# Four graph layers on eight cores: key bias packed with the key weights, four filling products, graph 3's adjacency divided ahead of its last product, and new orders on every engine

### Which function is being tuned?

```python
def _L0_gnn_ref(x, adj, Wq_w, Wq_b, Wk_w, Wk_b, Wv_w, Wv_b):
    query = jnp.einsum('bnd,od->bno', x, Wq_w) + Wq_b
    keyt = jnp.einsum('bnd,od->bno', x, Wk_w) + Wk_b
    value = jnp.einsum('bnd,od->bno', x, Wv_w) + Wv_b
    weight = adj * jnp.exp(jnp.einsum('bqd,bkd->bqk', query, keyt))
    weight = weight / jnp.sum(weight, axis=2, keepdims=True)
    return jnp.einsum('bqk,bkd->bqd', weight, value)

def _L3_gnn_ref(x, adj, W):
    deg = jnp.sum(adj, axis=-1, keepdims=True)
    agg = jnp.einsum('bij,bjf->bif', adj, x) / jnp.maximum(deg, EPS)
    cat = jnp.concatenate([x, agg], axis=2)
    return jax.nn.relu(jnp.einsum('bnf,of->bno', cat, W))

x = _layernorm(x + _L0_gnn_ref(...))   # attention weighted by the adjacency
x = _layernorm(x + _L1_gnn_ref(...))   # two steps of a learned transition matrix
x = _layernorm(x + _L2_gnn_ref(...))   # hypergraph convolution, 256 -> 512 -> 256
x = _layernorm(x + _L3_gnn_ref(...))   # own part and neighbours' part, divided by the degree
```

### Which lines change?

- The key bias comes as a column of the key weights' transfer; the transfer of the small columns (`cols`), which stood first in the queue, stands behind the four `xT` loads, and `fold_biases` and `bias_product` wait for it no more. `WvT` lands in another buffer (`w_bc[3]`).
- Four float32 products of ones (`fill`) stand between `fold_biases` and `v:0`; nothing reads them.
- For graph 3 alone the reciprocal degree is transposed and spread over the partitions (`arow`: two transposes on TensorE, a copy on ScalarE), and GpSimd multiplies the adjacency by it (`aN`) before it is split. Own part and neighbours' part of graph 3 then add up in one PSUM accumulation, the first half of nodes (`ya:3`, `ag:3`) and then the second (`ag_end`, now with its own part); `own:3` and the multiply-add of VectorE fall away for this graph.
- The step lists of all four compute engines are laid anew.

```diff
+FILL = 4
+SCALED = 3
 PE_ORDER = """
-    warm_up:0 fold_score:0 fold_biases:0 v:01 t:0 v:2 sT:0 t:1 v:3 t:2 sT:1 pv:0 t:3 gram:0 sT:2 fold_layer1:0 pv:1
-    drow:0 sT:3 x1T:0 gram:1 pv:2 y2:0 drow:1 siT:0 gram:2 x1T:1 pv:3 y10:0 drow:2 y2:1 x1T:2 sum_layer2:0 siT:1
-    z1:0 y2:2 gram:3 siT:2 y10:1 drow:3 z2:0 x1T:3 spread_layer2:0 y10:2 z1:1 y2:3 z1:2 siT:3 uT:0 z2:1 y10:3 z2:2
-    z1:3 h:0 uT:1 z2:3 h:1 uT:2 y:0 h:2 uT:3 y:1 h:3 u2:0 y:23 x3T:0 u2:1 yb:0 ya:0 u2:2 ag:0 x3T:1 u2:3 yb:1 x3T:2
-    ya:1 yb:2 x3T:3 ag:1 ya:2 yb:3 ag:2 ya:3 ag:3 ag_end:0
+    warm_up:0 fold_score:0 fold_biases:0 fill:0 v:01 t:0 v:2 sT:0 v:3 t:12 sT:1 pv:0 sT:2 gram:0 t:3 pv:1 drow:0
+    fold_layer1:0 x1T:0 gram:1 sT:3 pv:2 y2:0 gram:2 siT:0 drow:1 pv:3 x1T:1 y10:0 drow:2 sum_layer2:0 z1:0 x1T:2
+    y2:1 gram:3 siT:1 y2:2 z2:0 drow:3 siT:2 spread_layer2:0 y10:1 x1T:3 y10:2 y2:3 z1:1 siT:3 z1:2 uT:0 z2:1 y10:3
+    z2:2 z1:3 h:0 uT:1 arow:3 z2:3 h:1 uT:2 y:0 h:2 uT:3 y:1 h:3 u2:0 y:23 x3T:0 u2:1 yb:0 ya:0 u2:2 ag:0 x3T:1 u2:3
+    yb:1 x3T:2 ya:1 yb:2 x3T:3 ag:1 ya:2 yb:3 ag:2 ya:3 ag:3 ag_end:0
 """
...
 ACT_ORDER = """
-    xT_hi:0 value_hi:0 score_hi:0 xT_hi:12 v_hi:01 t_hi:0 xT_hi:3 HTb:0 eT:0 v_hi:2 t_hi:1 pT_hi:0 layer1_hi:0
...
+    xT_hi:0 value_hi:0 xT_hi:1 score_hi:0 xT_hi:2 v_hi:0 t_hi:0 v_hi:1 xT_hi:3 v_hi:2 eT:0 layer1_hi:0 pT_hi:0
...
 DVE_ORDER = """
-    start:0 layer1_aw:0 bias_product:0 value_lo:0 score_col:0 score_cols:0 score_lo:0 v_lo:0 HT:01 binv:01 t_lo:0
...
+    start:0 bias_product:0 value_lo:0 score_col:0 score_lo:0 score_cols:0 v_lo:0 HT:0 layer1_aw:0 binv:0 HT:1 binv:1
...
 POOL_ORDER = """
...
+    r_lo:1 u_lo:3 yf_lo:0 norm2:1 r_lo:23 norm3:0 norm2:2 yf_lo:1 norm2:3 aT_lo:0 yf_lo:2 norm3:1 aN:3 yf_lo:3
+    norm3:2 aT_lo:1 norm3:3 aT_lo:2 norm4:01 aT_lo:3 norm4:23 norm4_end:0
...
+        st_wkb = stage[0][:, 0:DT * DY].rearrange("p (k n) -> p k n", n=DY)
+        st_wk, bk_col = st_wkb[:, :, 0:D], st_wkb[:, :, D]
+        st_vT = w_bc[3][:, :, :]
...
-            packed("ld_cols", cols[:, 0:LOADED], "cols")
-            packed("ld_score", flat(st_wk), "Wkey")
+            packed("ld_score", flat(st_wkb), "Wkeyb")
             packed("ld_score", flat(st_wqb), "Wqb")
             load(xT, "xT", 0, ld_xT)
             packed("ld_value", flat(st_vT), "WvT")
             load(xT, "xT", 1, ld_xT)
             load(xT, "xT", 2, ld_xT)
+            load(xT, "xT", 3, ld_xT)
+            packed("ld_cols", cols[:, 0:LOADED], "cols")
             load(adj, "adjT", 0, ld_A)
-            load(xT, "xT", 3, ld_xT)
...
+            def aN(g):
+
+                pool.wait_ge(s["T"], g + 1)
+                pool.wait_ge(s["arow"], g - SCALED + 1)
+                pool.tensor_tensor(adjT[g][:, :, :], adjT[g][:, :, :], w_bc[g][:, 1:2, :].to_broadcast([P, NT, N]),
+                                   ALU.mult).then_inc(s["aN"], 1)
+
...
+            def arow(g):
+                act.wait_ge(s["arow_ps"], g - SCALED + 1)
+                act.activation(w_bc[g][:, 1, :], bank(g, 1)[:, 0], ACT.Copy).then_inc(s["arow"], 1)
+
...
                 act.wait_ge(s["y_ps"], g + 1)
                 act.wait_ge(ld_A[g], DMA)
+                if g >= SCALED:
+                    act.wait_ge(s["aN"], g - SCALED + 1)
                 high_part(edge[g][:, 0], adjT[g][:, :, :], "aT_hi")
...
             def bias_product(_):
 
                 dve.wait_ge(w["ld_score"], DMA * 2)
-                dve.wait_ge(w["ld_cols"], DMA)
                 dve.tensor_tensor(dots[:, 0:2], bq_col, bk_col, ALU.mult).then_inc(dve_own, own("bq_bk"))
...
-            def last_layer(g, tiles_, summed, ready):
-
-                near = bank(summed, 1)
-                dve.wait_ge(s["own"], g + 1)
+            def last_layer(g, tiles_, b, ready):
+
                 dve.wait_ge(s["ag_ps"], ready)
+                if g < SCALED:
+                    dve.wait_ge(s["own"], g + 1)
+                    for t in tiles_:
+                        dve.scalar_tensor_tensor(bank(g, 1)[:, t], bank(g, 1)[:, t], rinv3[g][:, t:t + 1], R3[g][:, t, :],
+                                                 ALU.mult, ALU.add).then_inc(dve_own, own("zs4", t))
                 for t in tiles_:
-                    dve.scalar_tensor_tensor(near[:, t], near[:, t], rinv3[g][:, t:t + 1], R3[g][:, t, :],
-                                             ALU.mult, ALU.add).then_inc(dve_own, own("zs4", t))
-                for t in tiles_:
-                    settled("zs4", t)
-                    dve.scalar_tensor_tensor(R3[g][:, t, :], near[:, t], 0.0, X3[g][:, t, :], ALU.max, ALU.add)\
+                    if g < SCALED:
+                        settled("zs4", t)
+                    dve.scalar_tensor_tensor(R3[g][:, t, :], bank(g, b)[:, t], 0.0, X3[g][:, t, :], ALU.max, ALU.add)\
                         .then_inc(dve_own, own("z4", t))
...
             def z4(g):
-                last_layer(g, (0, 1) if g < G - 1 else (0,), g, g + 1)
+                last_layer(g, (0, 1) if g < G - 1 else (0,), 1 if g < SCALED else 0, g + 1)
 
             def z4_end(_):
-                last_layer(G - 1, (1,), 0, G + 1)
+                last_layer(G - 1, (1,), 1, G + 1)
 
...
+            def fill(_):
+
+                for _ in range(FILL):
+                    pe.matmul(ps[1][:, 1, 0:P], ones[:, :], ones[:, :], start=True, stop=True)
+
             def fold_biases(_):
 
                 pe.wait_ge(w["ld_score"], DMA * 2)
-                pe.wait_ge(w["ld_cols"], DMA)
                 for d in range(DT):
                     plain(mm_qk_col[:, d:d + 1], lambda k: st_wq[:, k, tl(d)], lambda k: bk_col[:, k:k + 1], DT)
...
+            def arow(g):
+                pe.wait_ge(s["adeg"], g + 1)
+                pe.wait_ge(s["w1"], g + 1)
+                for j in range(NT):
+                    last = pe.transpose(bank(g, 1)[:, 0, tl(j)], rinv3[g][:, j:j + 1].to_broadcast([P, P]), ident[:, :])
+                last.then_inc(s["arow_ps"], 1)
+
...
                 if g == 0:
                     pe.wait_ge(w["w2_mid"], 1)
+                if g >= SCALED:
+                    pe.wait_ge(s["arow"], g - SCALED + 1)
                 pe.wait_ge(s["u_hi"], g + 1)
...
-            def own_part(g):
-
-                outs = halves(g, 0)
+            def own_part(g, outs, alone):
+
                 for n, (j, out) in enumerate(outs):
                     for k in range(DT):
                         for m, (a, b) in enumerate(((0, 0), (0, 1), (1, 0))):
-                            last = pe.matmul(out, feat[g][:, a, k, tl(j)], w3[b][:, k, :], start=(n == 0 and k == 0 and m == 0),
-                                             stop=(n == 1 and k == DT - 1 and m == 2))
+                            last = pe.matmul(out, feat[g][:, a, k, tl(j)], w3[b][:, k, :],
+                                             start=(n == 0 and k == 0 and m == 0),
+                                             stop=(alone and n == len(outs) - 1 and k == DT - 1 and m == 2))
                 return last
 
             def neighbours_part(g, outs):
+                for n, (i, out) in enumerate(outs):
+                    last = product(out, lambda k, a: edge[g][:, a, k, tl(i)], lambda k, b: val[g][:, b, k, 0:D], NT)
+                return last
+
+            def neighbours_onto(g, outs):
                 lhs, rhs = lambda i, k, a: edge[g][:, a, k, tl(i)], lambda i, k, b: val[g][:, b, k, 0:D]
+                pe.wait_ge(s["yb_hi"], g + 1)
                 pe.wait_ge(s["aT_lo"], g + 1)
+                for i, out in outs:
+                    for k in range(NT):
+                        for a, b in EARLY["rhs"]:
+                            pe.matmul(out, lhs(i, k, a), rhs(i, k, b), start=False, stop=False)
                 pe.wait_ge(s["yb_lo"], g + 1)
+                a, b = LATE["rhs"]
                 for n, (i, out) in enumerate(outs):
-                    last = product(out, lambda k, a: lhs(i, k, a), lambda k, b: rhs(i, k, b), NT)
+                    for k in range(NT):
+                        last = pe.matmul(out, lhs(i, k, a), rhs(i, k, b), start=False,
+                                         stop=(n == len(outs) - 1 and k == NT - 1))
                 return last
+
+            def last_layer(g):
+
+                return halves(g, 0) if g < G - 1 else halves(g, 0)[0:1]
 
             def ya(g):
                 pe.wait_ge(w["w3_lo"], 1)
                 pe.wait_ge(s["x3T_lo"], g + 1)
-                own_part(g).then_inc(s["ya_ps"], 1)
+                if g < SCALED:
+                    own_part(g, last_layer(g), True).then_inc(s["ya_ps"], 1)
+                else:
+                    own_part(g, last_layer(g), False)
 
             def ag(g):
-                neighbours_part(g, halves(g, 1) if g < G - 1 else halves(g, 1)[0:1]).then_inc(s["ag_ps"], 1)
+                if g < SCALED:
+                    pe.wait_ge(s["aT_lo"], g + 1)
+                    pe.wait_ge(s["yb_lo"], g + 1)
```

(69 more changed lines are left out.)

6 lines of the change are left out of this document (3 added, 3 removed).

### What did one profiled run look like?

One profiled execution on the slowest core, in us unless ns is written; L12 is line 12 of the kernel. 1 busy time (PEld: TensorE's weight loads), 2 busy tenths in 40 slices (PEclk: granted clock), 3 DMA queues, 4 the chain that ended last, 5 costly groups with the idle time before them and its releaser, 6 DMA issues.

```text
span 138.2 us, 2829 instructions; the slowest of 8 cores (136.2 to 138.2 us)
## 1 busy us (share of the span) xinstructions
PE 126.7 (92%) x978; PEld 122.6 (89%) x978; DVE 103.2 (75%) x341; ACT 95.1 (69%) x200; POOL 87.4 (63%) x116
## 2 busy tenths in 40 slices
...
GB/s 86 203 309 301 320 320 357 300 53 2 5 2 0 0 5 151 1 0 0 7 0 0 0 0 5 0 0 2 5 0 0 0 5 0 2 0 81 0 149 79
DMA packets 5342, 9.50 MB, mean 69 GB/s; under 512 B 720, under 2 KB 2128, under 8 KB 5328
## 3 DMA queue, kind: packets, MB, share of 16 engines
...
...
## 4 chain that ended last, share of the span: by engine, by line
PE 73%; DVE 6%; issue 6%; DMA 4%; POOL 4%; ACT 2%; SPq 1%; POOLq 0%; DVEq 0%; ACTq 0%
PE ps L959 32%; PE ps L966 16%; PE ps L947 12%; DMA rest<-in_WvT 4%; PE ps L1237 3%; PE ps L1107 3%; POOL feat L309 2%; PE ps L972 2%; PE ps L1100 1%; PE ps L1095 1%; DVE wk_lo L680 1%; ACT wk_hi L436 1%; DVE ps L905 1%; PE ps L1205 1%; POOL wide L349 1%
## 5 line engine op out<-in xcount | busy, mean ns | idle before, releaser
L315 POOL TENSOR_TENSOR sm<-sm,minus_half 128x2 f32<-128x2 f32 (+1 forms) x16 | 10.9, 684 | 11.8 <-DVE sm L718 11.1
L309 POOL TENSOR_TENSOR feat<-rest,feat 128x512 fp32r<-128x512 f32 x12 | 15.5, 1295 | 2.9 <-ACT feat L416 2.9
L309 POOL TENSOR_TENSOR feat<-wide,feat 128x512 fp32r<-128x512 f32 x4 | 5.1, 1281 | 12.8 <-ACT feat L416 12.8
L721 DVE TENSOR_TENSOR val<-ps,val 128x512 fp32r<-128x512 f32 x12 | 8.2, 686 | 3.6 <-ACT val L416 3.6
L947 PE MATMUL ps<-wk_hi,feat 128*128 128x512 f32 x32 | 10.9, 401 | 0.0
L959 PE MATMUL ps<-val,edge 128*128 128x258 f32 x64 | 9.2, 286 | 0.0
L416 ACT ACTIVATE feat<-rest 128x512 fp32r<-128x512 f32 x12 | 7.4, 626 | 2.6 <-DVE rest L810 2.5
L416 ACT ACTIVATE val<-ps 128x512 fp32r<-128x512 f32 x12 | 7.2, 599 | 2.8 <-PE ps L966 2.8
L959 PE MATMUL ps<-feat,edge 128*128 128x256 f32 x64 | 9.1, 285 | 0.0
L558 ACT ACTIVATE wide<-ps,cols 128x256 f32<-128x256 f32 x16 | 6.2, 471 | 3.4 <-PE ps L966 3.4
L959 PEld LDWEIGHTS ps<-val,edge 128*128 128x128 f32 x64 | 8.2, 189 | 0.3 <-issue 0.2
...
## 6 DMA issues: line engine op xcount, KB each, us to landing
...
```

The lines of the kernel that those rows point to most:

```text
L309: pool.tensor_tensor(lo, full, hi.bitcast(F32), ALU.subtract).then_inc(s[done], 1)
L315: pool.tensor_tensor(rstd[g][:, ts], veps[g][:, ts], minus_half[:, ts], ALU.pow).then_inc(s["rs"], 1)
L721: dve.tensor_tensor(lo, full, hi.bitcast(F32), ALU.subtract).then_inc(s[done], 1)
```

### How long did it take before?

| | |
|---|---|
| time, median of 3 | 140.96 us (139.34 to 141.74) |
| the profiled execution's own time | 139.98 us |
| its span on the slowest core (core 6) | 138.2 us; the eight cores 136.2 to 138.2 us |
| TensorE products busy | 126.7 us, 92% of the span |
| VectorE, ScalarE, GpSimd busy | 103.2, 95.1, 87.4 us (75%, 69%, 63%) |
| chain that ended last | 73% in TensorE, 6% VectorE, 4% DMA, 4% GpSimd |
| mean granted TensorE clock, by core | 0.974 to 0.995 |

### What was predicted before the run?

TensorE, busy 111.19 of 112 us from 20 to 132 us, was taken as the bound; start 1.4 + end 0.8 = 2.2 us off 140.96 us gave 138.7 us; expected 138.6 us, 8 in 10 within 136.8 to 140.6 us.

### What happened to the run time?

New time over old: 1.041, so slower.

| | before | after |
|---|---|---|
| time, median of 4 | 140.64 us (139.34 to 141.74) | 146.09 us (145.58 to 146.22) |
| ratio to before | | 1.041, 95% interval 1.033 to 1.049 |
| span of the profiled execution, eight cores | 136.2 to 138.2 us | 140.8 to 144.3 us |
| TensorE products busy, slowest core | 126.7 us | 131.5 us |
| VectorE busy, slowest core | 103.2 us in 341 instructions | 109.9 us in 339 instructions |

The kernel became 4% slower; 1.6% faster was forecast.

A forecast was written before the change was run, and what follows sets the result against it.

The forecast's parts named there:

- the new step lists count for nothing: TensorE from 20 to 132 us: relaying the lists can win at most the idle 0.8 us; nothing credited.
- The start: Ahead of TensorE's full stretch: weights land sooner and slow cores keep the clock; 0.4 + 1.4 - 0.4 = 1.4 us gain.
- the small transfer that no longer stands first: Start of the queue: without issuing the small columns first, the weights land about 0.4 us sooner.
- a clock that does not fall: TensorE from 10 to 14 us: slow cores keep full clock, twelve more products, worth about 1.4 us.
- full engines give back: Behind the start: nearly full VectorE and ScalarE give back some of the gain, counted as 0.4 us.
- The four filling products: TensorE before the first value product: four fills of 0.4 us just cover the 1.64 us idle time, keeping the clock.
- The end: Behind TensorE's full stretch, graph 3: 1.0 us leaves VectorE's chain, transposes cost 0.2 us; net gain 0.8 us.
- Two multiply-adds: End of the kernel: operations of 0.49 and 0.48 us leave VectorE's serial chain, 1.0 us gained.
- two transposes: Extra TensorE work for graph 3, counted in the end's net gain as a cost of 0.2 us.
- The other side: Misplaced ScalarE or VectorE step, or late fill: new waits of 3 us or more, 142 us; over 2% slower 0.05.

### Why was the prediction wrong?

**The step that failed: that the new step lists count for nothing.** The prediction took TensorE's busy share of 111.19 of 112 us as proof that it bounds the kernel, concluded that new lists could win at most 0.8 us there, and counted zero for them, with no term for what they could cost. A full engine shows how little can be won, and says nothing of how much can be lost. The engines that feed TensorE were nearly full as well, ScalarE busy 11.4 and VectorE 10.1 to 10.8 of the 12 us from 20 to 32 us. With the four old lists and all else of the change the kernel took 137.4 and 138.2 us, 0.983 of before (0.972 to 0.993); with the new lists it took 146.09 us, 1.041 of before (1.033 to 1.049). The new lists cost 8 us, and they are the whole of the loss: TensorE, which had waited for nothing over 0.2 us in that stretch, waited 1.8 us for VectorE at one step on every core and up to 1.8 us for ScalarE just before.

**The main cause that was found within the lists: they set VectorE's and GpSimd's SBUF work side by side, and the two exclude each other.** The low parts of layer 1's weights, three operations on VectorE, took 1.90 us before, while GpSimd was idle, and 4.07 us after, while GpSimd was at work beside them; in the new lists they stand ahead of a low part that TensorE needs next. One added wait that keeps GpSimd idle until they are done, all lists left as they are, brought them back to 1.89 us and the time from 146.09 to 142.58 us, the ratio from 1.041 (1.033 to 1.049) to 1.014 (1.003 to 1.024). That is 3.5 us of the 8 us, shown by an edit that does this alone. The Trainium skill, page "SBUF — State Buffer", section "SBUF: two separate sides", describes a port pair that VectorE and GpSimd lock in turn for a whole instruction, VectorE in operations with two SBUF inputs or in its two-port mode; by that rule the three should wait for GpSimd's operations to end, and the trace agrees: one took 0.69 us and two took 1.77 us, 1.1 us longer, beside two GpSimd operations, of which the second took 1.73 us, where it had been 1.30 us.

**What the gap did to the clock.** On the slowest core TensorE stood still for 1.3 and 1.8 us ahead of graph 1's scores, and the granted clock was 0.56 from 26 to 32 us, 20 products of 0.22 us where a core that kept 1.00 ran 44 of 0.12 us. From 20 to 32 us seven of eight cores had a mean of 0.72 to 0.87, before it was 1.00 on all eight; with GpSimd held off it was 1.00 again on seven. So the 3.5 us seem to hold two parts, the longer operations and the clock. No run took them apart; an estimate comes from the one core that had kept its clock, whose span went from 140.8 to 139.6 us with GpSimd held off, where the slowest core's went from 144.3 to 141.4 us: some 1.2 us at full clock, the rest by the clock. The prediction had priced the clock at the start, where the change mends it, and not at a place where the change might break it. The page "TensorE: Matmul & The Clock Gate" of the Trainium skill, section "What's actually happening", says that the throttled state is the default and activity releases it; the traces agree at the start before and behind this gap after. Idle time did not always bring the clock down: one core kept 1.00 with a wait of 1.8 us, and one with GpSimd held off kept it with 2.3 us.

**The remaining 4.7 us are not settled.** With GpSimd held off and with all lists old, one and the same core had spans of 139.6 and 134.8 us. About 3 of these 4.8 us are waits of TensorE that the old lists do not have: 1.0 us for graph 0's residual and 1.6 us at four more places, all for VectorE, and 0.7 us for ScalarE at graph 1's scores. That last one is a second cause beside the exclusion: ScalarE's high parts of layer 1's weights stand early in the new list and wait for the weights to land, and on the core that set the time TensorE waited 2.3 us behind them. What it is worth in time no run shows.

The traces also show more operations of the same kind that lengthened: beside these three, four groups of VectorE's SBUF work grew by 5.3 us in all on the slowest core, among them the sum of layer 1's biases (0.43 to 1.40 us), for whose successor TensorE waits 0.6 us. With GpSimd held off at the one step, three of the four stayed as long (910, 799 and 1395 ns an operation). That they make up VectorE's part of the rest is argued, not shown.

Moving single steps did not help: with the split put back behind the scores, the kernel took 144.7 us once and 148.0 to 148.5 us three times, and TensorE waited 2.6 us for graph 0's residual in its place; with that residual moved ahead too, it took 147.0 us, since the split met GpSimd again (2.98 us) and a wait of 2.5 us came up at the next step. Exchanging one engine's list gave 155 to 163 us: the lists of a set only work together. Nor is it the early place as such: moved ahead in the old lists, where GpSimd is idle for most of it, the split took 1.90 us, TensorE waited 0.7 us for it, and the kernel took 141.2 and 142.5 us.

**The start, half right.** The prediction counted 0.4 us for the small transfer that no longer stands first and 1.4 us for a clock that does not fall (its twelve products are 1.5 us at its own pace of 112 us for 884), less 0.4 us that full engines give back. Of the 0.4 us little reached TensorE: on the slowest core it was through with the folded biases 0.9 us sooner, but its first value product began at 11.01 us where it was 11.07 us (median of the cores 10.5 and 10.7 us), because VectorE's bias column stands behind the low part of the value weights, and ScalarE's high part of them, which waits for their landing on seven of eight cores, began at 8.5 us in the median where it was 8.6 us. The clock came out as forecast: from 10 to 14 us it is 1.00 on all eight cores after, where four of the eight had had 0.60 to 0.71; counted over the profiled executions of all runs, seven of 16 cores without the fills and two of 72 with them were below 1.00 there. The reason given for it did not hold. The four filling products were to cover the hole with 4 x 0.4 us; they took 1.14 us, TensorE stood idle for 1.46 us behind them, and the clock held even so. Every run with the fills also has the new order of transfers, so which of the two keeps the clock is open.

**The end, right, a little small.** Two multiply-adds of 0.49 and 0.48 us left VectorE's chain, and the time from the last product to the end of the span fell from 6.3 to 4.65 us, more than these two, as VectorE begins graph 3's first half 1.1 us ahead of the end of the last product, where it was 0.6 us. The wait ahead of graph 3's last products, for GpSimd's low part of the adjacency, grew from 0.21 to 0.67 us and gives part of it back, so that some 1.2 us stand against the 0.8 us forecast; the prediction had taken off 0.2 us, for two transposes, and nothing for this wait. All that is not in the lists was forecast at 2.2 us, 1.6%, and measured at 1.7% (0.7 to 2.8%); how this divides between start and end no run shows.

**The other side was named and priced too low.** It had new waits of 3 us or more from a misplaced step on the full ScalarE or VectorE, which gave 142 us, still within 2% of before; slower by over 2% had a chance of 0.05 and no sum of its own. The mechanism was near: the waits came, on these engines. The size was 5 us off, because the longer operations and the clock in the gap were in no term, and a reordering of every list around engines 84 to 95% full deserved far more than one chance in twenty.
